# Session weights held on the chip and picked by POOL, in place of 64 loads from memory

## The diff under test

All eight session matrices are loaded once, near the start, into a new tile `ws`, on both halves of the partitions (two loads of 256 KB). POOL, in place of one masking product per body, reads the session number of each batch into a register and multiplies that matrix out of `ws` with the mask into `wb`, one batch (64 partitions x 128) at a time, after the adds of each pair; in the last body it picks for three, three and two pairs of batches. `hid` now shares its memory with two slots of `wf`.

```diff
-        hid = sb("hid", [P, 2, 2, HALF])
+        hid = wf[:, 4:6].rearrange("p k (b t) -> p k b t", b=2)
...
+        ws = sb("ws", [P, SESS, HID])
...
-            def load_weights(i, k):
-
-                for b in range(2):
-                    s = sp.value_load(sids[0:1, bass.ds(i * GROUP + (2 * k + b), 1)], min_val=0, max_val=SESS - 1)
-                    sp.dma_start(wb[b * C:(b + 1) * C, bass.ds(i * PG + k, 1), :].rearrange("c q n -> c (q n)"),
-                                 w_sess[bass.ds(s, 1)].rearrange("s c n -> (s c) n")).then_inc(wb_loaded, 16)
...
+            for b in range(2):
+                sp.dma_start(ws[b * C:(b + 1) * C], w_sess.rearrange("s c n -> c s n")).then_inc(in_ws, 16)
...
-                    if isinstance(i, int) and i == 0 and k == 0:
-                        sp.wait_ge(in_sids, 16)
-                    elif k == 0:
-                        sp.wait_ge(wb_loaded, i * (GROUP * 16))
-                    load_weights(i, k)
...
-            def mask_weights(i):
-                own = bass.ds(i * PG, PG)
-                pool.wait_ge(wb_loaded, i * (GROUP * 16) + GROUP * 16)
-                nc.gpsimd.tensor_tensor(wb[:, own, :], wb[:, own, :],
-                                        cols[:, own, 2:3].to_broadcast([P, PG, HID]), ALU.mult
-                                        ).then_inc(wb_masked, 1)
+            def pick_weights(i, k):
+                pair = bass.ds(i * PG + k, 1)
+                for b in range(2):
+                    own = slice(b * C, (b + 1) * C)
+                    own_sid = pool.value_load(sids[0:1, bass.ds(i * GROUP + (2 * k + b), 1)], min_val=0, max_val=SESS - 1)
+                    nc.gpsimd.tensor_tensor(wb[own, pair, :], ws[own, bass.ds(own_sid, 1), :],
+                                            cols[own, pair, 2:3].to_broadcast([C, 1, HID]), ALU.mult
+                                            ).then_inc(wb_masked, 1)
+                    pool.wait_ge(wb_masked, i * GROUP + (2 * k + b + 1))
...
                 if not (isinstance(i, int) and i == 0):
                     pool.wait_ge(tables_done, 1)
-                    mask_weights(i - 1)
+                    pool.wait_ge(in_sids, 16)
+                    pool.wait_ge(in_ws, 32)
...
+                    if k % 2 == 1 and not (isinstance(i, int) and i == 0):
+                        pool.wait_ge(x_added, i * GROUP + (k + 1))
+                        if isinstance(i, int) and i == BODIES - 1:
+                            for n in range(3 * (k // 2), min(3 * (k // 2) + 3, 2 * PG)):
+                                pick_weights(i - 1 + n // PG, n % PG)
+                        else:
+                            pick_weights(i - 1, k // 2)
...
-            mask_weights(BODIES - 1)
...
-            pe.wait_ge(wb_masked, BODIES - 1)
+            pe.wait_ge(wb_masked, (BODIES - 1) * GROUP)
...
-                    pe.wait_ge(wb_masked, BODIES)
+                    pe.wait_ge(wb_masked, B)
```

More of the change, by code:

```diff
@@ L193, in build_program @@
         xc_loaded = [sem(f"xc_loaded{n}") for n in range(PG)]
-        wb_loaded = sem("wb_loaded")
+        in_ws = sem("in_ws")
         wb_masked = sem("wb_masked")
```

## The computation

```python
def L0(u, ..., D, length):          # u is (64, 64, 1024)
    K = get_kernel(log_dt, C, log_A_real, A_imag, 1024)   # (channels, 1024)
    y = irfft(rfft(u, n=2048) * rfft(K, n=2048)[None], n=2048)[..., :1024]
    y = y + u * D[:, None]
    return y * (arange(1024)[None, :] < length[:, None])[:, None, :]

def L1(x, session_ids, channel_counts, seq_lens, W_sess, b_sess, W2, b2):
    cmask = arange(64)[None, :] < channel_counts[:, None]
    xm = x * cmask[:, :, None]
    W = W_sess[session_ids]                       # (64, 64, 128) of (8, 64, 128)
    b = b_sess[session_ids]
    h = einsum('bct,bch->bht', xm, W) + b[:, :, None]
    h = gelu(h, approximate=False)
    out = einsum('bht,hs->bst', h, W2) + b2[None, :, None]
    return out * (arange(1024)[None, :] < seq_lens[:, None])[:, None, :]

x = x + L0(x, ..., length)
x = x + L1(x, session_ids, channel_counts, seq_lens, W_sess, b_sess, W2, b2)
```

## Baseline

| | before |
|---|---|
| time, median of 3 | 458.12 us |
| profiled execution: time / span | 457.11 us / 455.4 us |
| TensorE (PE) busy, whole span | 414.5 us, 91% |
| PE busy, 30 to 150 us / 150 to 260 us | 118.69 of 120 / 106.98 of 110 us |
| PE busy, 300 to 330 us | 22.15 of 30 us |
| VectorE (DVE) busy | 326.7 us |
| POOL busy | 186.1 us |
| POOL, one add of x, 128x512 | 1329 ns, 63 times |
| DMA moved | 103.52 MB, 96378 packets |
| session-weight loads `wb` | 64 of 32.0 KB, 3.2 us to landing |

### Profiler output for the unedited kernel

One profiled execution on the slowest core, in us unless ns is written; L12 is line 12 of the kernel. 1 busy time (PEld: TensorE's weight loads), 2 busy tenths in 40 slices (PEclk: granted clock), 3 DMA queues, 4 the chain that ended last, 5 costly groups with the idle time before them and its releaser, 6 DMA issues.

```text
span 455.4 us, 7897 instructions
## 1 busy us (share of the span) xinstructions
PE 414.5 (91%) x2272; PEld 250.5 (55%) x2272; DVE 326.7 (72%) x541; ACT 225.5 (50%) x302; POOL 186.1 (41%) x154
## 2 busy tenths in 40 slices
PE   2069999999999999999999999993999999999996
PEld 1036887878878778768767868861222222222221
DVE  6965998968966876967868865703577777777775
ACT  4339346455443544534544544600656565656563
POOL 4700434243243243234225224212456565656664
PEclk9999999999999999999999999996899999999999
DMA  3178498998989899889889989895279978898893
GB/s 75 27 213 255 126 296 241 261 271 260 247 246 264 231 264 264 231 238 268 244 234 271 256 232 291 221 185 111 75 234 261 267 254 239 255 268 250 242 288 138
DMA packets 96378, 103.52 MB, mean 227 GB/s; under 512 B 10078, under 2 KB 79846, under 8 KB 96358
## 3 DMA queue, kind: packets, MB, share of 16 engines
q1 hardware_dynamic: 64646, 88.02, 68.7%
q10 hardware_dynamic: 31712, 15.26, 12.4%
HBM read 69.41 MB, written 33.85 MB: 227 GB/s over the span
## 4 chain that ended last, share of the span: by engine, by line
SPq 30%; PE 29%; DMA 22%; DVE 8%; issue 7%; ACT 2%; ACTq 1%; POOL 1%; DVEq 0%
SPq L269 19%; PE ps_y L853 15%; DMA kr<-krow 15%; PE ps_t L861 14%; DMA xcd<-yst 4%; SPq L280 4%; SPq L279 3%; SPq L255 3%; DVE stack L601 1%; DMA wf<-kr 1%; DVE wl L672 1%; DVE yst L677 1%; POOL yst L421 1%; DMA ld<-in_L_cond_log_dt 1%; ACTq L441 0%
## 5 line engine op out<-in xcount | busy, mean ns | idle before, releaser
L421 POOL TENSOR_TENSOR yst<-yst,xin 128x512 f32<-128x512 f32 x63 | 82.4, 1329 | 168.1 <-DVE yst L677 167.9
L512 ACT ACTIVATE hid<-ps_y,cols 128x512 f32<-128x512 f32 x128 | 81.0, 684 | 73.6 <-PE ps_y L853 73.6
L801 PE MATMUL ps_y<-wh,xh 128*128 128x384 f32 (+2 forms) x320 | 114.7, 358 | 2.1 <-DVE wl L672 1.3
L431 POOL TENSOR_TENSOR z<-z,xc 128x512 f32<-128x512 f32 x63 | 80.0, 1270 | 61.4 <-DVE z L739 61.4
L801 PE MATMUL ps_y<-wh,xl 128*128 128x384 f32 (+2 forms) x320 | 104.2, 326 | 0.0
L672 DVE TENSOR_TENSOR wl<-wf,wh 128x896 fp32r<-128x896 f32 x64 | 69.8, 1095 | 47.7 <-ACT wh L485 47.5
L801 PE MATMUL ps_y<-wl,xh 128*128 128x384 f32 (+2 forms) x320 | 103.9, 325 | 0.0
L485 ACT CAST wh<-wf 128x896 fp32r<-128x896 f32 x64 | 58.5, 940 | 67.0 <-DMA wf<-kr 67.0
L853 PE MATMUL ps_y<-xc,wb 64*128 64x512 f32 x256 | 73.8, 655 | 7.9 <-DMA xc<-xcd 7.9
L801 PEld LDWEIGHTS ps_y<-wh,xh 128*128 128x128 f32 x320 | 60.1, 188 | 36.9 <-issue 26.4
L739 DVE SCALAR_TENSOR_TENSOR z<-ps_t,b_col,tmask 128x512 f32<-128x512 f32 x64 | 48.1, 751 | 44.3 <-PE ps_t L861 44.3
(11 more groups left out here) (122 smaller groups left out, 316.5 us busy)
## 6 DMA issues: line engine op xcount, KB each, us to landing
wf<-kr SPq DMA_DIRECT2D x31, 1024.0 KB, 6.9
xcd<-yst SPq DMA_DIRECT2D x128, 128.0 KB, 6.3
out<-z SPq DMA_DIRECT2D x31, 512.0 KB, 5.2
xin<-in_x ACTq DMA_DIRECT2D x116, 128.0 KB, 6.6
xc<-xcd SPq DMA_DIRECT2D x28, 512.0 KB, 4.4
wb<-in_L_cond_W_sess SPq DMA_DIRECT2D x64, 32.0 KB, 3.2
xin<-in_x SPq DMA_DIRECT2D x12, 128.0 KB, 3.1
xc<-xcd SPq DMA_DIRECT2D x2, 768.0 KB, 10.8
```

What stands on the lines that cost most here:

```text
L421: nc.gpsimd.tensor_tensor(own, own, xin[:, k // 2, k % 2], ALU.add).then_inc(x_added, 1)
L431: nc.gpsimd.tensor_tensor(z[:, m % ZRING, half], z[:, m % ZRING, half], xc[:, m % PG, half], ALU.add).then_inc(out_done, 1)
L512: nc.scalar.activation(hid[:, k % 2, b, :], ps_h[:, k % 2, b, :], ACT.Gelu, bias=cols[:, k // 2, b:b + 1]).then_inc(hid_done, 1)
L801: last = nc.tensor.matmul(dst, v[:, xs, h, cols], lags(w, (2 * k + h) % 4, c, duos), start=(c == 0 and t == 0), stop=False)
```

## Measured

Faster: a run takes 2.5% less time than it did.

The changed kernel took 446.86 us (median of 4 runs, 446.16 to 447.39), the kernel before 458.28 us (4 runs): ratio 0.9749, 95% interval 0.9727 to 0.9771.

The account below looks back on a forecast made before the run. It took busy TensorE to bound the convolution stage, and an older yst store, behind SyncE's loads, the hand-over. Stores earlier -3, late adds +1, less waiting and traffic -1: -3 us, so 455.1 us, range 451.8 to 458.7.

Parts of the forecast that it names:

- The convolution stage gains almost nothing, because TensorE is busy 97 to 99% of it.: Convolution stage, 30 to about 301 us: with TensorE this busy, removing 64 small loads gives almost nothing.
- SyncE's weight loads hold back the stores behind them by about 3 us at the hand-over.: Hand-over to the session stage: without one pair's loads, older yst stores go out about 3 us earlier; gain limit 5.7 us.
- A pick costs about 1.1 us on POOL.: POOL, per 64x128 matrix picked from ws: 0.4 us of product plus 0.7 us of register read.
- the 0.7 us put down for the register read: POOL, per pick: register read estimated from SyncE's, 2.8 less 1.89 us of issue, halved, 0.45; POOL may be slower.
- Late adds at the hand-over cost 1 us.: Last body on POOL: six picks, 6.6 us, between two pairs' adds make the adds slip by about a us.
- If a pick costs 2 us, the kernel ends near 461 us.: Slow case on POOL: six picks take 12 us and hold back the last pairs' adds and stores by 4 to 6 us.
- The traffic of 2 MB: Convolution stage: the 64 removed loads are 2 MB of 103.5 MB, so their removal gives almost nothing there.

## Looking back

### Why the prediction was wrong

The forecast was 3 us less (455.1 us), nearly all of it won where the convolution stage hands over to the session stage; measured were 11.4 us less. The main cause of the measured 11.4 us is SyncE's in-order list. With its register reads and loads it needed 17.3 us on average for two pairs of the convolution stage (17.6 in the cycle shown), where TensorE needs 16.1; from the 11th pair to the 28th the pace was 8.70 us a pair, and with them gone it is 8.05, 11.0 us less. With 56 of the loads and their register reads put back on SyncE the kernel took 460.7 us; with the same loads on ScalarE's queue and no register reads it took 447.1. With the loads on SyncE but without the register reads it took 447.05, with the reads but without the loads 446.9: either alone stays below TensorE's 16.1 us. The forecast had the sign right by another way than the one that gave the time: the hand-over, from which it drew the gain, gave 0.8 us.

- **"The convolution stage gains almost nothing, because TensorE is busy 97 to 99% of it."** This step failed, and it was over four fifths of the result (9.3 of the 10.8 us of span): TensorE ends its convolutions at 291.99 in place of 301.33 us. Busy time of pipelined matmuls says that something is in flight, not how fast work goes. The windows from 125 to 272 us show it; before:

```profile
125.00:272.00 147.00, 142.85 (x917) 111.68 (x915) 109.50 (x174) 68.33 (x84) 50.41 (x38) 1.00 0.89 250
```

and after:

```profile
125.00:272.00 147.00, 147.00 (x982) 120.22 (x982) 113.11 (x180) 72.08 (x90) 74.75 (x74) 1.00 0.88 262
```

  TensorE's busy time rose by 3%, its matmuls and weight loads by 7%. The Trainium skill, "Perfetto Trace Analysis", section "Identifying the Most-Contended Engine", calls matmul busy time a poor measure and points to the busy share of the weight loads; the trace agrees, with 76% of the stretch before and 82% after (111.68 and 120.22 of 147). The page before also had the plain signs: 30% of the chain on SyncE's sequencer and 22% on DMA, 67.0 us of ScalarE's waits for Toeplitz tiles, and a SyncE that waited for no engine.
- **"SyncE's weight loads hold back the stores behind them by about 3 us at the hand-over."** Right in part: the loads held back SyncE's list in every cycle of the stage, not only at its end. VectorE's wait for an old store of yst, 11.1 us before, is gone; it waits 1.45 us for TensorE. But the last body's loads were not the whole of it: with the loads back in all bodies but the last, VectorE still waited 6.20 us for an old store.
- **"A pick costs about 1.1 us on POOL."** Right for most picks of the last body, 1.13 us each, 0.40 of product and 0.73 of gap. Over all 64 it is 1.7 us (40.6 us of products and 67.3 of idling before them); in the usual pairs POOL had the time. That the 0.7 us put down for the register read came out is partly luck: the working took a row of 1.89 us for the two issues on SyncE, which also spans the second register read. One issue is 0.56 us, so by the same working a read on SyncE is 0.84 and not 0.45.
- **"Late adds at the hand-over cost 1 us."** Mis-sized: four picks stand for 5.1 us between POOL's last adds (292.43 to 297.58), and the last product, ready at 292.94, waits 4.6 us for its add. With those four moved behind the last add alone the kernel took 440.28 us, 6.6 us less, of which 1.8 us come from TensorE's clock, which no longer falls (1.00 in place of 0.53 in the stretch of the first session matmuls). So the hand-over gave 0.8 us in all, where 3 were forecast.
- **"If a pick costs 2 us, the kernel ends near 461 us."** Its condition did not come about; but the way in which it would act, picks in front of adds, did cost 6.6 us at the picks' real size.

The traffic of 2 MB cost nothing that was measured: whole loads on ScalarE's queue left the time at 447.1 us, and loads with 1/16 of the bytes on SyncE, with their register reads, left it at 456.7.

### What to carry to other kernels

Add up what one in-order queue has to do in a loop, its issues, register reads, address work and the landings that it waits for, and compare the sum with the engine that should set the pace; a queue that waits for no engine, here SyncE, sets the pace itself. A wait of that queue ahead of a transfer is not all slack: here the landing behind it took some 2 us less where there was such a wait. Read the pace from the distance of equal events or from counts of instructions, not from TensorE's busy time. A removal that takes the sum under the threshold gives all that the loop was losing and no more: here the removal of either half of SyncE's extra time, the register reads or the issues, gives the same 11 us as the removal of both. And where small work moves to another in-order engine, put it behind that engine's last urgent instruction: four picks ahead of the last add cost 6.6 us.

### What the runs showed of the hardware

- A session number read into a register, with its address work, cost SyncE about 1 us per load (2.13 us for two), nearly twice the 0.56 us of issuing the load itself, and at least 0.73 us per pick on POOL.
- The issue of a load of 64 rows took 0.56 us on SyncE, with a session number from a register or a fixed one; of 4 rows it took 0.31 us.
- The landing of the same 16 KB kernel store took 5.1 to 5.5 us where SyncE's list had no pauses (5.32 us with 1/16 of the bytes in the weight loads). Where the list had pauses, the load that waits for the store went out 3.0 to 4.1 us behind the store's issue. In the kernels without pauses it was 9.7 to 9.8 us from the 1 MB Toeplitz load ahead of the store to the one behind it. Why it is so was not separated.
- TensorE's clock stood at 0.53 in the four us behind 7.1 us without a matmul, and at 1.00 behind 2.1 us: eight session matmuls took 3.77 and 1.99 us.
